# Alternating turns and A1's products ahead of the matmuls in the first product of a two-layer LoRA kernel

### Which function is being tuned?

```python
# x: (8, 512, 2048) float32; W0, W1: (2048, 2048); A, B: 32 adapters of rank 16
A = lora_A0[ids0]; B = lora_B0[ids0]
x = x + (einsum('bsd,od->bso', x, W0) + bias0
         + einsum('bsr,bor->bso', einsum('bsd,brd->bsr', x, A), B))
A = lora_A1[ids1]; B = lora_B1[ids1]
x = x + (einsum('bti,oi->bto', x, W1) + bias1
         + 2 * einsum('btr,bro->bto', einsum('bti,bir->btr', x, A), B))
```

### What does the change do?

TensorE: in a step past 2 with four banks to turn and two parts to multiply, it turns the first part, multiplies one older part, turns the second part, multiplies the other, and then does the step's 12 matmuls with nothing between. ScalarE: the first part's copies come ahead of A1's bank copy and the second split, but behind the first split; the high split of A's folded half comes one step later and early in it. VectorE: the low split of A comes one step later, in step 15 the low splits of the parts come first, and the eviction of m = 6 moves behind the low split of the weights. GpSimd: B1's rows are gathered after the sum of step 5 instead of step 3.

```diff
--- before.py
+++ after.py
@@ -907,7 +907,7 @@
                     pool.wait_ge(w_lo_ready, s - RAW + 1)
                 nc.gpsimd.tensor_tensor(w_raw[:, s % RAW, :], v_part[:, n0 % PRAW, mm, :],
                                         v_part[:, n1 % PRAW, mm, :], ALU.add).then_inc(w_summed, 1)
-                if s == 3:
+                if s == 5:
                     pool.wait_ge(a1_lo_ready, len(A1_ORDER))
                     gather_rows(1, b1_rows, lora_b1, b1_loaded)
 
@@ -1096,15 +1096,20 @@
                 if g == 0:
                     for k in range(KS, KH):
                         x_split_hi(0, k)
+                elif (v := a_unit_at(g - 1)) is not None:
+                    a_split_hi(v)
                 load_second(g + 2 + RAW2)
                 for n in parts_split(g)[:1] if g > 1 else []:
                     split_part_hi(n)
+                for n in PARTS_AT.get(g, [])[:1] if g > 1 else []:
+                    for mm in range(2):
+                        copy_part(n, mm)
                 for n in PART_ENDS:
                     if PART_G_AT[n] == g:
                         copy_part_g(n)
                 for n in parts_split(g)[1:] if g > 1 else []:
                     split_part_hi(n)
-                for n in PARTS_AT.get(g, []) if g > 1 else []:
+                for n in PARTS_AT.get(g, [])[1:] if g > 1 else []:
                     for mm in range(2):
                         copy_part(n, mm)
                 if g == 2:
@@ -1129,8 +1134,6 @@
                     x_split_hi(qq, k)
                 if j == 4 and i in (M4, M3) and pl >= PRE:
                     h_split_hi(pl, DOWN[i][0])
-                if (v := a_unit_at(g)) is not None:
-                    a_split_hi(v)
 
         @block.vector
         def _(dve):
@@ -1379,8 +1382,10 @@
             for g in range(NG + 4):
                 q, j = divmod(g, STEPS)
                 pl, i = divmod(q, NPROD)
+                for n in parts_split(g) if g == STEPS - 1 else []:
+                    split_part_lo(n)
                 for qq, m in evictions(g):
-                    if qq == M5 and m >= MH - 2:
+                    if qq == M5 and m == MH - 1:
                         evict(qq, m)
                 if g + 2 < NG:
                     w_split_lo(g + 2)
@@ -1388,11 +1393,11 @@
                     for k in range(KS, KH):
                         x_split_lo(0, k)
                 for qq, m in evictions(g):
-                    if qq == M5 and 2 <= m < MH - 2 or qq == M3:
+                    if qq == M5 and 2 <= m < MH - 1 or qq == M3:
                         evict(qq, m)
                 if (v := a_unit_at(g)) is not None:
                     a_add(v)
-                for n in parts_split(g) if g > 1 else []:
+                for n in parts_split(g) if g > 1 and g != STEPS - 1 else []:
                     split_part_lo(n)
                 if g == 2:
                     dve.wait_ge(t_copied, 4)
@@ -1472,7 +1477,7 @@
                 for qq, m in evictions(g):
                     if qq == M5 and m < 2 or qq > M3:
                         evict(qq, m)
-                if (v := a_unit_at(g)) is not None:
+                if g > 0 and (v := a_unit_at(g - 1)) is not None:
                     a_split_lo(v)
 
         @block.tensor
@@ -1638,7 +1643,14 @@
                         turns = []
                     elif s == 1:
                         turns = [(n, mm) for n in PARTS_AT[0] for mm in range(2)]
-                    if s not in (1, 2):
+                    paired = s > 2 and len(turns) == 4 and len(products) == 2
+                    if paired:
+                        for half, n in enumerate(products):
+                            for n_turn, mm_ in turns[2 * half:2 * half + 2]:
+                                turn_part(n_turn, mm_)
+                            add_part_g(n)
+                        turns = []
+                    elif s not in (1, 2):
                         for n in products:
                             add_part_g(n)
                     if s == 1:
```

### What did one profiled run look like?

One profiled execution on the slowest core, in us unless ns is written; L12 is line 12 of the kernel. 1 busy time (PEld: TensorE's weight loads), 2 busy tenths in 40 slices (PEclk: granted clock), 3 DMA queues, 4 the chain that ended last, 5 costly groups with the idle time before them and its releaser, 6 DMA issues.

```text
span 2070.8 us, 27867 instructions
## 1 busy us (share of the span) xinstructions
PE 2054.0 (99%) x9374; PEld 1707.2 (82%) x9374; DVE 1603.2 (77%) x2188; ACT 725.8 (35%) x1294; POOL 718.5 (35%) x517
## 2 busy tenths in 40 slices
PE   8999999999999999999999999999999999999999
PEld 7887888888888888888888888888888888888887
DVE  7698867977888787678878677877677886777885
ACT  6562323333233333333333333333333333333332
POOL 2135314540405442213453121544040555131443
PEclk9999999999999999999999999999999999999999
DMA  9976658985747895746896655798564789574776
GB/s 364 289 268 211 201 158 264 295 284 160 236 117 231 251 312 169 214 121 213 245 321 191 194 160 167 231 302 264 155 202 134 220 271 314 146 221 118 218 221 193
DMA packets 284665, 458.02 MB, mean 221 GB/s; under 512 B 27244, under 2 KB 90732, under 8 KB 284012
## 3 DMA queue, kind: packets, MB, share of 16 engines
q1 hardware_dynamic: 216808, 331.97, 51.9%
q10 hardware_dynamic: 67428, 122.19, 19.9%
q0 software_dynamic: 288, 2.10, 0.2%
HBM read 382.75 MB, written 74.45 MB: 221 GB/s over the span
## 4 chain that ended last, share of the span: by engine, by line
PE 90%; DVE 2%; DMA 1%; issue 1%; ACT 0%; SPq 0%; POOL 0%; DVEq 0%; ACTq 0%
PE acc L1677 28%; PE acc L1683 28%; PE acc L1688 28%; PE h_acc L1590 2%; PE h_acc L1586 2%; PE acc L1600 1%; DVE w_lo L1148 1%; DMA w_raw<-v_t 1%; PE h_acc L1589 1%; DVE vp_lo L1143 0%; DMA x_pre<-w_t 0%; DVE c_acc L1256 0%; DVE x_sum L1163 0%; DVE c_out L1305 0%; DVE x_pre L1276 0%
## 5 line engine op out<-in xcount | busy, mean ns | idle before, releaser
L937 POOL TENSOR_TENSOR w_raw<-w_raw,w_second 128x512 f32<-128x512 f32 x464 | 653.8, 1410 | 1222.0 <-DMA w_second<-wc_t 668.6
L1148 DVE TENSOR_TENSOR w_lo<-w_raw,w_hi 128x512 fp32r<-128x512 f32 x672 | 581.9, 869 | 403.6 <-ACT w_hi L974 401.3
L974 ACT ACTIVATE w_hi<-w_raw 128x512 fp32r<-128x512 f32 x672 | 424.1, 632 | 1227.8 <-PE acc L1688 1063.9
L1677 PE MATMUL acc<-xop_hi,w_hi 128*128 128x512 f32 x2688 | 725.4, 391 | 3.2 <-ACT w_hi L974 2.5
L1683 PE MATMUL acc<-xop_lo,w_hi 128*128 128x512 f32 x2688 | 723.4, 390 | 0.0
L1688 PE MATMUL acc<-xop_hi,w_lo 128*128 128x512 f32 x2688 | 722.8, 390 | 0.1
L1677 PEld LDWEIGHTS acc<-xop_hi,w_hi 128*128 128x128 f32 x2688 | 502.7, 188 | 107.5 <-ACT w_hi L974 4.1
L1688 PEld LDWEIGHTS acc<-xop_hi,w_lo 128*128 128x128 f32 x2688 | 504.2, 188 | 104.4 <-DVE w_lo L1148 0.4
L1683 PEld LDWEIGHTS acc<-xop_lo,w_hi 128*128 128x128 f32 x2688 | 504.1, 188 | 103.6 <-DVE xop_lo L1174 0.2
L1174 DVE TENSOR_TENSOR xop_lo<-x_sum,xop_hi 128x512 fp32r<-128x512 f32 x240 | 158.7, 682 | 3.2 <-ACT xop_hi L990 2.4
L1163 DVE TENSOR_TENSOR x_sum<-x_in 128x512 f32<-128x512 f32 x160 | 158.1, 988 | 0.7
(11 more groups left out here) (117 smaller groups left out, 991.9 us busy)
## 6 DMA issues: line engine op xcount, KB each, us to landing
w_raw<-wc_t SPq DMA_DIRECT2D x448, 256.0 KB, 3.8
w_second<-wc_t ACTq DMA_DIRECT2D x320, 256.0 KB, 4.5
w_raw<-v_t SPq DMA_DIRECT2D x208, 256.0 KB, 4.2
w_second<-v_t ACTq DMA_DIRECT2D x144, 256.0 KB, 4.8
x_in<-x_t SPq DMA_DIRECT2D x128, 256.0 KB, 5.9
out_t<-c_out SPq DMA_DIRECT2D x128, 256.0 KB, 5.2
w_part<-w_t SPq DMA_DIRECT2D x32, 512.0 KB, 8.6
v_t<-v_part SPq DMA_DIRECT2D x32, 512.0 KB, 9.1
```

The source lines that it names most:

```text
L937: nc.gpsimd.tensor_tensor(w_raw[:, r, :], w_raw[:, r, :], w_second[:, n % RAW2, :], ALU.add if sign > 0 else ALU.subtract).then_inc(w_summ ...
L974: nc.scalar.activation(flat(w_hi[:, s % RING, :, :]), w_raw[:, r, :], ACT.Copy).then_inc(w_hi_ready, 1)
L1148: nc.vector.tensor_tensor(flat(w_lo[:, s % RING, :, :]), w_raw[:, s % RAW, :], f(flat(w_hi[:, s % RING, :, :])), ALU.subtract).then_inc(w_ ...
L1677: nc.tensor.matmul(bank[:, :], w_hi[:, s % RING, kk, :], xop_hi[:, place, :], start=(k == 0), stop=False)
```

### How fast was the old version?

| | before |
|---|---|
| median of 3 runs | 2073.41 us |
| the profiled execution | 2072.59 us, span 2070.8 us |
| TensorE matmul busy | 2054.0 us, 99% |
| VectorE busy | 1603.2 us, 77% |
| ScalarE busy | 725.8 us, 35% |
| GpSimd busy | 718.5 us, 35% |
| granted TensorE clock | 0.999 |

### What happened to the run time?

Run time went up by 0.89%.

The changed kernel took 2093.3 us (median, 2092.26 to 2094.02) against 2073.9 us before on the same chip: 1.0089 times the time, 95% interval 1.0077 to 1.0100, so 19.4 us slower.

A forecast was written before the change was run, and what follows sets the result against it. TensorE, 99% busy over steps 3 to 12 of the first product, was taken to set the pace. Terms +19.5 - 0.8 - 0.5 = +18.2 us gave 2091.6 us, 8 times in 10 between 2083 and 2097; slower 0.92.

The forecast's parts named there:

- The step's pace: TensorE, steps 3 to 12 of the first product: 7.36 us a step against 7.43, some 0.5 us saved in ten.
- The wait: TensorE's second turns, ten steps: waits for ScalarE's split and copy, 1.95 us each, 19.5 us added in all.
- The gap in front of an eviction: TensorE at 58.38 us: the 0.79 us gap before a bank still being evicted should vanish, counted as -0.8 us.
- The rest of the change: Splits of A one step later and B1's gather later: said to have slack, priced at zero.

### Why was the prediction right?

**The main cause.** In each of ten steps TensorE's second turns wait for a copy that stands on ScalarE behind a split, and that split waits for products which TensorE has only just done. One and the same step grew from 7.39 to 9.34 us, and the ten waits sum to 18.1 us in the trace. With the copies moved ahead of the split in just these ten steps the kernel took 2077.9 us instead of 2093.3; with TensorE's new order and the copy order that it needs put alone into the old kernel it took 2095.1 us with the same ten waits; and with 1.44 us more products in front of the second turns the wait shrank from 1.78 to 0.35 us and the kernel took 2079.9 us. Position, presence and size of the wait all answer to this one chain.

The Trainium skill, "Perfetto Trace Analysis", section "Tensor Engine Instruction (MATMUL, LD_WEIGHTS)", says that ScalarE and VectorE take their instructions strictly first in, first out. The trace agrees: ScalarE idled 1.67 us in front of the split with a copy behind it whose bank had long been filled.

**The step's pace.** The forecast took 7.43 us a step before and 7.36 us of pure issue after, from turns and products measured where they had once stood without the big matmuls. That is 0.07 us less; its sum rounded this down to 0.05 us a step. With the wait taken out, step 9 is 7.36 us, against 7.39 us before, and step 4 is 7.38 us, against the 7.43 us of the forecast. So standing turns and products together costs nothing and gains 0.03 to 0.05 us in such a step, at most the 0.5 us in ten that the sum had. The gain doesn't hold to the end: step 11 took 7.77 us against 7.56 us before.

**The wait.** It was put at 1.95 us: split 1.06, copy 0.59, 0.3 for drain and hand-overs. The steps with and without it differ by 9.34 - 7.36 = 1.98 us. The 0.3 us stood on no row; in step 9 the split begins 0.97 us ahead of the copy, the copy's row is 0.58 us long, and some 0.4 us of the 1.98 are left for the rest. The trace's own figure for the gap, 1.78 us, is smaller because it is counted from a modelled end. The same section of the Trainium skill says that TensorE's end times are estimated from the instruction's size. The trace agrees: a product's row is 0.28 us long where the next product starts 0.12 us after it. The difference between two starts needs no end.

**The gap in front of an eviction.** The forecast had a gap of 0.79 us in step 5, in front of a PSUM bank still being evicted, go; it did. But the forecast looked no further along that chain: the second products come later, so VectorE's low split behind them and then its small preparations for B1's product come later, and TensorE waited 1.05 us in front of that product and 0.54 us in front of the next. This gain was more than given back. A wait for a part still being loaded, 1.26 us in step 3, also was not seen: its turns now come 2.9 us of products earlier.

**The rest of the change.** B1's later gather, A's later splits and VectorE's new order were priced at zero or not at all. Alone, with ScalarE's part order of before, they took 2072.6 us against 2074.0, within the uncertainty; added to TensorE's new order, 2093.3 against 2095.1, where the intervals of the two ratios overlap. Two waits for VectorE's low split at the end of the product, 1.6 us before, are gone; with TensorE's order alone one of 1.3 us stood. One effect of theirs shows in the traces, in the second product. Before, ScalarE stood idle for 8.92 us in front of A's high split, which VectorE had not yet made ready, with the weights' high splits behind it, and TensorE waited 2.29 us for these (start us, us, instruction xcount [idle before <-releaser], ScalarE's and then TensorE's timeline):

```profile
187.54 1.06 ACT L999 ACTIVATE a_split<-b_half 128x1024 fp32r<-128x1024 f32 x1 [8.92 <-DVE b_half L1181]
...
188.50 1.66 ACT L974 ACTIVATE w_hi<-w_raw 128x512 fp32r<-128x512 f32 x3
```

```profile
189.17 1.34 PE L1677 MATMUL acc<-xop_hi,w_hi 128*128 128x512 f32 x4 [2.29 <-ACT w_hi L974]
```

None of the six kernels in which A is split a step later has this wait; the one with TensorE's order alone has it still. But the changed kernel has several shorter waits instead, and from 145 us to the end its listed waits sum to 2.8 us, against 2.7 us before. What the later gather or the later splits of A do each by itself was not timed.

**Where the number is luck.** The forecast was +18.2 us and the measured +19.4. What the forecast left out is of this size too, and partly cancels: 1.26 us for the load and 1.6 us around B1's product against 1.6 us of waits for the low split. So the wait is right in cause, place and size, and the last microsecond of the total shows nothing.

**What the forecast did not have.** ScalarE's order is good or bad only together with TensorE's. With TensorE's old order, turns among the matmuls, moving the first copies ahead of the second split took the kernel from 2072.6 to 2081.8 us. In the changed kernel, with the copies ahead of the first split, doing so also in the steps that keep the old order cost 4.0 us (2081.9 against 2077.9 us). Neither was in the sum; both lie in kernels that were not the one forecast.

**What stays open.** With the ten waits repaired the kernel is still 3.9 us above the one before (ratio 1.0016). Its trace shows waits of 1.1 us for a copy in step 5, of 1.05 and 0.54 us around B1's product, and of 0.64, 1.37 and 0.54 us for VectorE's low split in steps 12 and 13; which of them could be had back was not tried. So the new order has shown no gain of its own: its steps in the middle are 0.03 to 0.05 us shorter, and its edges cost more than that.

### What carries over to other kernels?

When one engine's stream is reordered, read the other engines' streams in their written order and ask of each result that is now wanted sooner what stands ahead of it there, and what that waits for. Here one copy of 0.6 us, ready to run, stood behind a split that waited for the consumer's own last work, and a gain of 0.03 to 0.05 us a step became a loss of 1.95 us. The order of the helper has to follow the order of the engine it serves, step by step: the same swap gave back 11.4 us when made everywhere and 15.4 us when made only where the consumer's order was new.

### What did the runs show of the hardware?

**TensorE's clock behind a gap.** Where the changed kernel had kept TensorE's old order, TensorE waited 2.85 and 3.21 us, and was granted 0.57 and 0.58 of its 2.4 GHz in the 4 us behind each, so it ran at its lower level of 1.2 GHz for most of them. Products then started 0.21 us apart instead of 0.12. Fifteen of them took 3.33 us (124.86 to 128.19), where at 0.12 us each they take 1.8 us: by these starts that gap cost about 1.5 us more than its length. The ten waits of 1.78 to 2.06 us in the changed kernel did not do this; from 40 to 145 us it was granted 1.00. Yet the wait of 1.87 us in front of B1's product, with the second turns behind both products, did. The wait of 2.29 us behind A's split was followed by a granted clock of 0.57 between 190 and 194 us before, and by 1.00 with TensorE's order alone, where TensorE's wait is as long. So in these runs the length of a gap alone does not tell whether the clock falls.

**Scatter at the start.** Busy time and clock of TensorE between 10 and 20 us, after and then before (stretch, us, busy and instructions, granted clock, DMA share, GB/s):

```profile
10.00:20.00 10.00, 9.98 (x45) 0.83 1.09 362
```

```profile
10.00:20.00 10.00, 9.85 (x52) 1.00 1.09 355
```

In the kernel after TensorE had just waited 1.39 us for the first `xop_hi`, against 0.72 us before, and was granted 0.83 of its clock on average in this stretch. Its second step began 0.96 us later (15.01 against 14.05). The kernel with the copies moved in every step had waited 0.97 us there and shows 0.83 too. The code up to there is the same in all of them, so this is a scatter of the start and no effect of the change. The kernel before lost as much in step 2, in front of turns whose part was still being loaded; the last piece of it landed at 30.70 us:

```profile
30.79 0.63 PE L1526 MATMUL acc<-ident,w_part 128*128 128x128 f32 x4 [1.45 <-issue]
```

None of the other seven kernels shows this wait. The matmuls of step 2 began at 31.17 us before and at 30.25 us after, so the changed kernel was 0.92 us ahead when its new order began, and nothing of its loss comes from the start.
